# Cross attention and gated FFN: six context ring places, moved transposes, and GpSimd at two low parts

### What does this kernel compute?

```python
def _L0_xattn_ref(hidden_states, memory_tokens, memory_mask):
    scores = jnp.einsum('bsd,bmd->bsm', hidden_states, memory_tokens) * scale
    scores = jnp.where(memory_mask[:, None, :], scores, neg_inf)
    attn = jax.nn.softmax(scores, axis=-1)
    readout = jnp.einsum('bsm,bmd->bsd', attn, memory_tokens)
    ...
def _L0_ffn_ref(hidden_states, ln1_w, ln2_w, Wq, Wk, Wv, Wo, A, B, W_in_base, W_up_base, W_down):
    x = _rmsnorm(hidden_states, ln1_w)
    attn = _attention(x, Wq, Wk, Wv, Wo)
    mod = MOD_SCALE * jnp.tanh(attn @ A)
    h = _rmsnorm(residual, ln2_w)
    gate = jax.nn.silu(h @ W_in_base.T + mod * (h @ A) @ B)
    up = h @ W_up_base.T
    return residual + gate * up @ W_down.T
...
x = x + _L0_xattn_ref(_layernorm(x, axis=-1), ctx_2048, mask_BxS2_bk0)
x = x + _L0_ffn_ref(_layernorm(x, axis=-1), ...)
```

### What does the change do?

In the fold, the weight products go ahead of the first mean, and the folded weights are turned after the first tile's scores and scaled after its probabilities are begun. The ring of raw context pieces has 6 places instead of 4; `xa` has one buffer instead of two; the loads are in another order. TensorE turns the probabilities behind the first score piece and z behind the sixth; ScalarE and VectorE follow in that order, and the root for z and x moves to the next step. GpSimd makes the low parts of pieces 4 and 5 (the fifth and sixth) of each batch's context, which were VectorE's. The last down product does the first half of its first four additions before it waits for the rest of the hidden part. The semaphore increments of `wait_alone` are gone in this stage.

```diff
-        for g in range(HP // GP):
-            pe.wait_ge(self.wvT_ready, 2 * g + 2)
+    def turn_wvT(self, pe):
+        nc = self.nc
+        pe.wait_ge(self.wvT_ready, HP // self.GP * 2)
+        for g in range(HP // self.GP):
...
-    RING = 4
+    RING = 6
...
-            def batch(b, last):
-                if not last:
+            def batch(b):
+                load_cx(b, range(CXR))
+                if b < B - 1:
                     load_xa(Tile(b, 2))
-                load_cx(b)
+                    load_xT(Tile(b, 2))
+                load_cx(b, range(CXR, MC))
                 load_xb(Tile(b, 0))
-                if not last:
+                if b < B - 1:
                     load_mask(b + 1)
                     load_xa(Tile(b, 3))
-                    first.load(sp, b + 1, passed["sp"])
+                    load_xT(Tile(b, 3))
+                    first.load(sp, b + 1, range(first.RING))
                 load_xb(Tile(b, 1))
+                if b < B - 1:
+                    first.load(sp, b + 1, range(first.RING, DC))
...
+            def cx_low(b, ms):
+                for m in ms:
+                    wait(pool, cx_lo, b * MC + m)
+                    wait(pool, cx_hi, b * MC + (m + 1))
+                    rows = rows_of(m)
+                    nc.gpsimd.tensor_tensor(cx[rows, m, 1, :], ctx_raw[rows, m % CXR, :], cx[rows, m, 0, :].bitcast(F32),
+                                            ALU.subtract).then_inc(cx_lo, 1)
+
             def step(at):
                 t, tm2 = at(1), at(-2)
+                if at(0) is not None and at(0).par == 1:
+                    cx_low(at(0).batch, (4, 5))
...
                     for c in range(DC):
-                        if t1 is not None and c == (DC // 2 if tm1 is None else 0):
-                            if tm1 is None:
-                                pe.wait_ge(fold.wv_evac, 16)
+                        if t1 is not None and c == (DC - 1 if tm1 is None else 0):
                             mean_transposed(t1)
...
-                        if c == DC - 3 and tm1 is not None:
+                        if c == 0 and tm1 is not None:
                             prob_transposed()
+                        if c == DC - 3 and tm2 is not None:
+                            z_transposed()
+                    if tm1 is None:
+                        fold.turn_wvT(pe)
...
             fold.make_woaT(pe)
-            pe.wait_ge(fold.ident_ready, 1)
+            fold.turn_woaT(pe)
+            fold.make_wvT(pe, 0)
             mean_transposed(Tile(0, 0))
-            fold.make_wvT(pe)
-            pe.wait_ge(fold.wv_evac, 8)
+            fold.make_wvT(pe, 1)
             schedule(pe, step)
...
                 if tm1 is not None:
                     wait(act, pT_done, tm1.count())
                     wait(act, cx_used, (tm1.count() - 1) * MC)
                     nc.scalar.activation(pT[:, 0].rearrange("p (a b) t -> p a (b t)", a=2),
                                          ps_t[0][:, :, 0:3 * TS], ACT.Copy).then_inc(pT_hi, 1)
+                if t1 is not None or tm2 is not None:
+                    root(at.step, tm2, t1)
+                if odd:
+                    cx_high(t.batch, (3, 4))
...
-                        first.split_high(act, t.batch + 1, range(LATE))
-                if tm1 is not None or at(2) is not None:
-                    root(at.step, tm1, at(2))
+                        first.split_high(act, t.batch + 1)
...
                 if odd and t1 is not None:
-                    first.split_low(dve, t.batch + 1, range(DC // 2, LATE))
+                    first.split_low(dve, t.batch + 1, range(DC // 2, DC))
...
+            def last_down(n, k):
+                pe.wait_ge(wd_lo, n * 2 + 2)
+                pe.wait_ge(hid_lo, n * 4 + 1)
+                for at in range(4):
+                    pe.wait_ge(added, n * ADDS + (at - 3))
+                    down_part(n, k, at, 0)
+                pe.wait_ge(hid_lo, n * 4 + 3)
+                for at in range(4):
+                    down_part(n, k, at, 1).then_inc(down_done, 1)
+                down(n, k, range(4, ADDS))
...
-            down(2 * NP - 1, 1)
+            last_down(2 * NP - 1, 1)
```

More of the change, by code:

```diff
@@ L162, in make_wvT @@
         last.then_inc(self.woa_done, 1)
+    def make_wvT(self, pe, half):
+        nc, LC, GP = self.nc, self.LC, self.GP
         pe.wait_ge(self.woa_ready, 2)
-        for hp in range(HP):
+        for hp in range(half * GP, (half + 1) * GP):
             if hp % LC == 0:
@@ L171, in make_wvT @@
                                         self.wv[:, hp, h * 512:(h + 1) * 512], start=True, stop=True)
-            if g == GP - 1:
-                last.then_inc(self.wvT_done, 1)
-        for g in range(HP // GP):
-            pe.wait_ge(self.wvT_ready, 2 * g + 2)
+        last.then_inc(self.wvT_done, 1)
+    def turn_wvT(self, pe):
+        nc = self.nc
+        pe.wait_ge(self.wvT_ready, HP // self.GP * 2)
+        for g in range(HP // self.GP):
             for q in range(2):
@@ L199, in copy_woa, with copy_wvT @@
                                  self.ps_woa[rows, 0:DC * R].rearrange("p (c r) -> p c r", r=R), ACT.Copy).then_inc(self.woa_ready, 1)
[L201 to L205, removed]
+    def copy_wvT(self, act, g):
+        act.wait_ge(self.wvT_done, g + 1)
+        for h in range(2):
+            self.nc.scalar.activation(self.wvT[:, g, h * 512:(h + 1) * 512], self.ps_wvT[2 * g + h][:], ACT.Copy).then_inc(self.wvT_ready, 1)
     def find_valid(self, dve):
@@ L230, in __init__, with load @@
         self.hi, self.lo, self.used = sem("ctT_hi"), sem("ctT_lo"), sem("ctT_used")
-    def load(self, sp, b=0, passed=None, chunks=range(DC)):
+    def load(self, sp, b=0, chunks=range(DC)):
         for c in chunks:
-            wait_alone(sp, self.lo, b * DC + (c - self.RING + 1), passed)
-            sp.dma_start(self.raw[:, c % self.RING, :],
-                         self.dram["ctxT"][bass.ds(b, 1), c].rearrange("o p m -> p (o m)")).then_inc(self.loaded[c % self.RING], 16)
+            slot = (b * DC + c) % self.RING
+            wait(sp, self.lo, b * DC + c - self.RING + 1)
+            sp.dma_start(self.raw[:, slot, :],
+                         self.dram["ctxT"][bass.ds(b, 1), c].rearrange("o p m -> p (o m)")).then_inc(self.loaded[slot], 16)
     def split_high(self, act, b=0, chunks=range(DC)):
         for c in chunks:
-            wait(act, self.loaded[c % self.RING], (b * (DC // self.RING) + (c // self.RING + 1)) * 16)
+            slot = (b * DC + c) % self.RING
+            wait(act, self.loaded[slot], ((b * DC + c) // self.RING + 1) * 16)
             wait(act, self.used, b * (2 * DC) + (c + 1 - DC))
-            self.nc.scalar.activation(self.parts[:, c, 0, 0:M], self.raw[:, c % self.RING, :], ACT.Copy).then_inc(self.hi, 1)
+            self.nc.scalar.activation(self.parts[:, c, 0, 0:M], self.raw[:, slot, :], ACT.Copy).then_inc(self.hi, 1)
     def split_low(self, dve, b=0, chunks=range(DC)):
@@ L246, in split_low @@
             wait(dve, self.hi, b * DC + (c + 1))
-            self.nc.vector.tensor_sub(self.parts[:, c, 1, 0:M], self.raw[:, c % self.RING, :],
+            self.nc.vector.tensor_sub(self.parts[:, c, 1, 0:M], self.raw[:, (b * DC + c) % self.RING, :],
                                       self.parts[:, c, 0, 0:M].bitcast(F32)).then_inc(self.lo, 1)
@@ L324, in _, with load_cx @@
         def _(sp):
-            def load_cx(b):
-                for m in range(MC):
-                    wait_alone(sp, cx_lo, b * MC + (m - CXR + 1), passed["sp"])
+            def load_cx(b, ms):
+                for m in ms:
+                    wait(sp, cx_lo, b * MC + (m - CXR + 1))
                     sp.dma_start(ctx_raw[rows_of(m), m % CXR, :],
@@ L332, in load_xa, with load_xT @@
             def load_xa(t):
-                wait(sp, xst_ready, t.count(2) - 4)
-                sp.dma_start(xa[:, t.par, :], dram["x"][bass.ds(t.index * TS, TS), :]).then_inc(xa_in[t.par], 16)
+                wait(sp, xst_ready, t.count(2) - 2)
+                sp.dma_start(xa[:], dram["x"][bass.ds(t.index * TS, TS), :]).then_inc(xa_in, 16)
+            def load_xT(t):
                 wait(sp, xnT_lo, t.count() - 2)
@@ L338, in load_xb @@
             def load_xb(t):
-                wait_alone(sp, resid_out, (t.count() - 2) * 16, passed["sp"])
+                wait(sp, resid_out, (t.count() - 2) * 16)
                 sp.dma_start(xb[:, t.par, :], dram["x"][bass.ds(t.index * TS, TS), :]).then_inc(xb_in[t.par], 16)
             def load_mask(b):
-                wait_alone(sp, bias_ready, b, passed["sp"])
+                wait(sp, bias_ready, b)
                 sp.dma_start(mask8[:], dram["mask"][bass.ds(b, 1), :].to_broadcast([TS, M])).then_inc(mask_in, 16)
-            def batch(b, last):
-                if not last:
+            def batch(b):
+                load_cx(b, range(CXR))
+                if b < B - 1:
                     load_xa(Tile(b, 2))
-                load_cx(b)
```

(130 more changed lines are left out.)

19 lines of the change are left out of this document (4 added, 15 removed).

### Where does the old version spend its time?

One profiled execution on the slowest core, in us unless ns is written; L12 is line 12 of the kernel. 1 busy time (PEld: TensorE's weight loads), 2 busy tenths in 40 slices (PEclk: granted clock), 3 DMA queues, 4 the chain that ended last, 5 costly groups with the idle time before them and its releaser, 6 DMA issues.

```text
span 2679.5 us, 39863 instructions
## 1 busy us (share of the span) xinstructions
PE 2597.4 (97%) x13352; PEld 2303.2 (86%) x13352; DVE 1803.9 (67%) x3481; ACT 1047.4 (39%) x2037; POOL 659.6 (25%) x478
## 2 busy tenths in 40 slices
PE   6999997999999899999999999998999999999999
PEld 3888886999999788888888888887888888888887
DVE  4888874777777576566656665677665666566656
ACT  3566653666666433222322232223332223222321
POOL 0011112000010142323232323223323232323231
PEclk8999998999999899999999999999999999999999
DMA  7888879100010221111121112154111111211122
GB/s 258 262 276 277 274 238 297 36 24 24 24 46 1 84 73 57 64 64 56 48 71 52 65 51 71 48 180 155 56 55 65 64 56 48 71 51 64 52 71 79
DMA packets 93094, 261.81 MB, mean 98 GB/s; under 512 B 9590, under 2 KB 34134, under 8 KB 92990
## 3 DMA queue, kind: packets, MB, share of 16 engines
q1 hardware_dynamic: 87358, 234.78, 26.5%
q0 software_dynamic: 5632, 25.69, 2.7%
HBM read 226.32 MB, written 34.12 MB: 97 GB/s over the span
## 4 chain that ended last, share of the span: by engine, by line
PE 63%; DMA 1%; DVE 1%; issue 0%; ACT 0%; POOL 0%; SPq 0%; DVEq 0%; ACTq 0%
PE ps_d L1325 23%; PE ps_w L1303 10%; PE ps_x L1303 10%; PE ps_y L1303 10%; PE ps_z L1303 10%; DMA wd_raw<-in_w_down 1%; DMA out<-out_acc 0%; PE ps_w L1311 0%; PE ps_y L1311 0%; PE ps_z L1281 0%; DVE wd L1482 0%; PE ps_y L1281 0%; DVE w L1478 0%; PE ps_x L1281 0%; DVE ffn_tmp L1490 0%
## 5 line engine op out<-in xcount | busy, mean ns | idle before, releaser
L1325 PE MATMUL ps_d<-wd,hid 128*128 128x512 f32 x2688 | 618.0, 390 | 2.6 <-issue 2.6
L1325 PEld LDWEIGHTS ps_d<-wd,hid 128*128 128x128 f32 x2688 | 505.6, 188 | 108.1 <-issue 3.0
L1243 POOL TENSOR_TENSOR w_raw<-w_raw,ln 128x1024 f32<-128x1024 f32 x128 | 241.5, 1907 | 847.8 <-DMA w_raw<-in_w_up 509.0
L1521 DVE TENSOR_TENSOR out_acc<-ps_d,out_acc 128x512 f32<-128x512 f32 x448 | 308.5, 689 | 165.6 <-PE ps_d L1325 161.7
L1384 ACT ACTIVATE wd<-wd_raw 128x1024 fp32r<-128x1024 f32 x64 | 67.9, 1061 | 587.2 <-PE ps_d L1325 467.0
L1478 DVE TENSOR_TENSOR w<-w_raw,w 128x512 fp32r<-128x512 f32 x257 | 198.6, 773 | 27.8 <-ACT w L1379 27.8
L1379 ACT ACTIVATE w<-w_raw 128x512 fp32r<-128x512 f32 x257 | 156.9, 622 | 98.2 <-POOL w_raw L1243 86.8
L1397 ACT ACTIVATE gate<-gate 128x448 f32<-128x448 f32 x128 | 74.0, 578 | 269.6 <-DVE gate L1490 269.6
L745 POOL TENSOR_TENSOR w_raw<-w_raw,s_tmp 128x512 f32<-128x512 f32 x65 | 86.2, 1326 | 312.8 <-DVE w L1478 312.2
L454 PE MATMUL ps_s<-z_first 128*112 128x376 f32 x768 | 148.3, 348 | 8.4 <-DVE z_first L247 8.4
L454 PEld LDWEIGHTS ps_s<-z_first 128*112 128x112 f32 x768 | 134.8, 183 | 12.7 <-DVE z_first L247 10.3
(11 more groups left out here) (239 smaller groups left out, 5035.5 us busy)
## 6 DMA issues: line engine op xcount, KB each, us to landing
w_raw<-in_w_in SPq DMA_DIRECT2D x66, 512.0 KB, 4.3
w_raw<-in_w_up SPq DMA_DIRECT2D x64, 512.0 KB, 4.2
wd_raw<-in_w_down SPq DMA_DIRECT2D x64, 512.0 KB, 5.0
ctT_raw<-in_ctxT SPq DMA_DIRECT2D x64, 375.0 KB, 8.8
ctx_raw<-in_ctx SPq DMA_DIRECT2D x40, 512.0 KB, 9.1
zT_dram<-z_last POOLq DMA_DIRECT2D x16, 896.0 KB, 5.3
z_first<-zT_dram SPq DMA_DIRECT2D x16, 896.0 KB, 11.7
xa<-in_x SPq DMA_DIRECT2D x16, 448.0 KB, 9.1
```

Source lines behind the costliest of these rows:

```text
L1243: nc.gpsimd.tensor_tensor(raw[:, i], raw[:, i], keep["ln2"][:].unsqueeze(2).to_broadcast([P, DC, P]), ALU.mult).then_inc(weights.scaled, 1)
L1325: last = nc.tensor.matmul(ps_d[(2 * k + at) % 4][:], hid[:, g, u, j * P:(j + 1) * P], wd[:, g, v, h * 512:(h + 1) * 512], start=(g == 0 an ...
L1521: nc.vector.tensor_tensor(part, ps_d[(2 * k + at) % 4][:], part, ALU.add).then_inc(added, 1)
```

### What were the times without the change?

| | us |
|---|---|
| Median of 3 runs | 2678.23 (2677.77 to 2682.2) |
| Profiled execution, own time | 2681.41 |
| Its span | 2679.5 |
| TensorE matmul busy in the span | 2597.4 |
| VectorE busy | 1803.9 |
| ScalarE busy | 1047.4 |
| GpSimd busy | 659.6 |
| TensorE busy from 0 to 60 us | 36.40 |
| TensorE busy from 60 to 120 us | 54.01 |
| TensorE busy from 200 to 300 us | 96.56 |
| TensorE busy from 300 to 400 us | 93.70 |
| TensorE busy from 1000 to 2600 us | 1591.31 |

### What happened to the run time?

New time over old: 1.002, so close to no change.

| | before | after |
|---|---|---|
| Median of 20 runs, us | 2680.39 (2677.07 to 2684.45) | 2686.28 (2678.91 to 2691.88) |
| Ratio, 95% interval | | 1.002 (1.0014 to 1.0027) |
| Profiled execution, own time / span, us | 2681.41 / 2679.5 | 2691.88 / 2689.6 |
| TensorE's first readout starts, us | 73.89 | 65.32 |
| Self attention's first product starts, us | 434.79 | 445.44 |

The kernel became 0.2% slower, 5.9 us by the medians; the profiled executions lie 10.1 us apart by their spans. The profiled execution of the changed kernel is its slowest of the 20, so what is added up from its trace is somewhat more than what the median run lost. The start was won and more than that was lost in the batches behind it.

What follows compares the result with a forecast made beforehand. TensorE was taken to bound the kernel nearly everywhere, leaving only its idle time in cross attention and the short end stage to win: 11 + 5 + 2.5 = 18.5 us, so 2660 us, range 2647 to 2673 us.

Steps and rivals of the forecast that it cites:

- the steady term: Steady work: of 13.5 us of TensorE waits (11.0 for the probabilities' low part, 2.5 for z), 5 us come back.
- its way to the other side: Over 7 batches, late pieces delay z (28 us) and GpSimd's pieces delay readouts (12 us): 2705 us; chance of slower 0.06.
- The start: Start of the cross attention stage: of TensorE's waits of 16.2 us, 11 us come back.
- four waits of 16.2 us: Cross attention's start: 3.0 us first mean, 5.7 folded weights, 4.8 second mean, 2.7 context pieces in the second batch's scores.
- The last down product: Short stage at the end: idle 2.6 us; first halves need only early hidden parts, so 2.5 us come back.
- GpSimd: Context pieces five and six: estimated 2.7 us per piece of 1024 on GpSimd, wanted last, so this stays hidden.

### Why was the prediction wrong?

The prediction was 2660 us, 18.5 us won; the kernel took 2686.28 us against 2680.39 us (ratio 1.002, interval 1.0014 to 1.0027).

**The main cause.** In the first tile of each batch z came late, and TensorE waited for it. The seventh and eighth pieces of the transposed context load behind an activation load, which waits for a residual write; ScalarE must split both pieces before it copies the turned probabilities and takes the root, on which z hangs. The kernel before split only five pieces ahead of its root and the last three behind it; the change put all eight in front, and had TensorE ask for z two score pieces earlier. The z waits from 130 to 470 us were 21.3 us where they had been 2.5 us, and with nothing altered but the splits of those two pieces, put behind the root, the kernel took 2660.15 us with no z wait left in steady work (ratio 0.9923 to before, interval 0.9903 to 0.9943). With only the load order put back, the two pieces ahead of the activation load, the z waits were 13.4 us and the ratio was 0.9982 (0.997 to 0.9994); with z turned behind the last score piece they were 12.0 us and the ratio was 0.9958 (0.9941 to 0.9974). A price came on top that is not in the row of the wait: after six of seven waits TensorE ran on for a while at half clock (granted clock 0.50 from 134 to 139 us), together some 12.2 us by the distances from z to the readout.

**The step that failed** is the steady term: of 13.5 us of waits for the turned probabilities and for z, "I expect 5 us back". The prediction had the mechanism in its own words, that the late pieces hold ScalarE ahead of the next tile's work, and its way to the other side had 4 us in every second tile, 28 us over 7 batches. Measured were 2.94 to 3.58 us a batch in six of them and 2.12 us in the batch before, 21.4 us, and 12.2 us of low clock behind them, for which it had no term. It took the late pieces as a discount on the gain and not as the likeliest case, though the chain could be added up: the residual write, a load of 448 KB and two pieces of 375 KB stood between the end of one tile and ScalarE's next copy. The old waits did go away (those for the low part of the probabilities from 11.0 to 1.7 us); the new chain took more than their place. From the first readout to the second-last one TensorE needed 310.6 us before and 330.5 us after, 19.8 us more.

**The start** came near its 11 us, but not as it was added up. The prediction's four waits of 16.2 us reach into the second batch's scores. The first readout starts 8.57 us earlier (73.89 to 65.32 us), and the waits for context pieces in the second batch's scores fell by 1.7 us (3.79 to 2.08 us), together 10.3 us. The waits down to the first readout give less than half of the 8.57 us: they add up to 25.6 us before and 21.6 us after. Much of the rest is clock, which was in no term: before, 24 and 36 score matmuls behind two waits took 5.65 and 9.12 us (granted clock 0.73 from 51 to 57 us and 0.67 from 62 to 71 us), where the same numbers take 4.34 and 6.42 us at full clock; after, only one such stretch is left (0.70 from 55 to 60 us). The waits of 3.03 and 5.65 us are gone, and a wait of 2.98 us ahead of the first scores is new. The one of 4.79 us, which the prediction called that for the second mean, is for the third tile's: VectorE now scales the folded weights ahead of that tile's statistics, and it grew to 7.21 us.

**The last down product** was mis-sized the other way: 2.5 us were expected, 4.4 us came (27.31 to 22.95 us from the end of the product ahead). The wait of 2.63 us had a tail that its row doesn't show: the 84 matmuls behind it took 20.91 us (granted clock 0.54 from 2655 to 2658 us), and 19.36 us without it (granted clock 1.00 from 2667 to 2672 us).

**GpSimd** was judged rightly as hidden. The estimate was 2.7 us for a piece; the 16 took 2.40 us at the median, VectorE's 32 took 1.22 us. The Trainium skill, "GPSIMD Engine Reference", section "3.1 Elementwise — side-by-side cycle accounting", has a two-input add of 2048 columns at 1.96 times VectorE's time. The trace agrees, with 1.97 for this subtraction of 1024 columns. With both pieces back on VectorE the changed kernel had ratio 1.0006 (0.9993 to 1.0018), and with the two splits behind the root as well 0.9916, against 0.9923 with GpSimd. No difference could be measured.

**What was not in the sum.** Self attention and the FFN up to the last down product took 3.8 us longer (2217.4 to 2221.2 us, from self attention's first product to the end of the product ahead of the last down), though their code is the same; with the splits behind the root it was 2223.8 us. The waits for the probabilities and their turned copies in self attention rose from 3.6 us to 6.2 and 8.4 us, so most of it lies there. The ledger of the two profiled executions, of which the changed kernel's is its slowest of 20, closes with it: -8.6 at the start, +19.8 in the batches, -0.6 from the second-last readout to self attention, +3.8 here and -4.4 at the end are the 10.1 us between the spans (rounded; 2679.5 to 2689.6). That stage's loads and buffers meet it at another moment and place; which of these does it was not tried and stays open.

### What carries over to other kernels?

When work is moved ahead of a wait, follow the engines that run their lists in order: a split of something that is needed much later, put in front of a copy and a root that are needed next, hands the whole delay of its load on to them. Where a load stands behind a buffer that a write must free, add up the write, the load and the pieces behind it before the gain is counted. And price a wait of TensorE with its tail, one that is removed as well as one that is made: the clock may be at half behind it, which no row of waits shows. Here it was a part of what the start and the last down product won, and it cost 12.2 us in the batches.

### What did the runs show of the hardware?

Behind idle times of 2.12 to 3.58 us for z TensorE's granted clock mostly fell (it was 0.50, the 1.2 GHz level, from 134 to 139 us). In four of seven first tiles it was already low when work began again: the 8 turnings took 1.75 or 1.76 us instead of 0.93 to 0.99 us, and the 12 score matmuls behind the wait at 133.88 us took 4.08 instead of 2.29 us. In two (275.13 and 370.45 us) the turnings still took 0.99 us and the clock fell during the score matmuls. It did not happen every time. After 3.09 us of wait at 230.01 us the clock stayed full, after 2.95 us at 133.88 us it did not, and with the late pieces ahead of the xb load all the six waits from 130 us on, of 1.62 to 2.89 us, were followed at full clock. A wait can thus cost almost twice its length (2.95 and 2.44 us at 133.88); the changed kernel's 20 runs also spread further (2678.91 to 2691.88 us, against 2677.07 to 2684.45 us before). The mean granted clock goes roughly with the time: it was 0.984 in the runs of 2691.88 and 2687.31 us, and 0.988 and 0.989 in those of 2678.91 and 2682.69 us. That the clock behind the z waits makes this spread is likely but not shown.
